# Two tables of expert tiles in a top-2 mixture of experts behind a retention layer, in place of one

## The diff under test

There are two tables. The first has 24 tiles (three groups of 8): full tiles only, from the counts of the first five of the eight groups of batches; it is worked out inside the last group of batches. Its tiles wait only for the rows of those five groups. The router's work and the row scatters of the last groups go into the first two groups of tiles. The second table has the 56 other tiles: the whole count of each expert, rounded up to tiles, less those already used, with the rows counted back from the expert's last row; the fourth group of tiles waits for it and for all rows. Since a tile that is counted back may begin ahead of an expert's first row, the 128 pad rows now stand in front of each region, whose place needs no count, and one transfer at the start writes them. The scaling of the weights goes into the groups of batches, 12 pieces in place of two, the weights of the experts are loaded more evenly, and the transposed tiles use one bank of PSUM in place of two. The loop over the groups of tiles is unrolled. The softmax weights of the two experts are worked out behind the tiles.

```diff
@@ -34,7 +34,11 @@
 PAIRS = TG // 2
 QUAD = 4
 NTG = NT // TG
-ZEROED = 7
+T_EARLY = 3
+NT1 = T_EARLY * TG
+NT2 = NT - NT1
+R_EARLY = 4
+ZEROED = 8
...
-    c[:, C_BASE:C_BASE + E] = np.arange(E) * REG
+    c[:, C_BASE:C_BASE + E] = np.arange(E) * REG + P
...
+        P_XT, P_DOWN = ps[:, 4, :], [ps[:, i, :] for i in (5, 6)]
+        P_CNT = [ps[:, 2, P:P + E], ps[:, 7, 2 * P:2 * P + E]]
+        P_PHASE = [ps[:, 5, 0:2 * NT1], ps[:, 7, 3 * P:3 * P + 2 * NT2]]
...
         def tiles_loop(eng, body):
 
-            for T in range(2):
-                body(T, T % 2)
-            with eng.Fori(1, NTG // 2 - 1) as u:
-                body(u * 2, 0)
-                body(u * 2 + 1, 1)
-            for T in range(NTG - 2, NTG + 2):
+            for T in range(NTG + 2):
                 body(T, T % 2)
...
+        def experts_of(g):
+
+            return (2 * g - 2, 2) if g < 3 else (3 * g - 5, 3)
...
-        def fill(eng, half):
-
-            eng.wait_ge(s["tab"], 3)
-            for row in table(eng, fill_i, half, NULL_ROW - P):
-                eng.dma_start(xg[bass.ds(row, P), :], pad[:, :]).then_inc(s["fills_done"], 16)
...
+            sp.dma_start(phase[:, :], bank_phase).then_inc(s["phase_in"], 16)
+            sp.wait_ge(s["pad_ready"], 2)
+            sp.dma_start(xg[0:NULL_ROW, :].rearrange("(e r) w -> r e w", e=E)[0:P],
+                         pad[:, :].unsqueeze(1).to_broadcast([P, E, ROW])).then_inc(s["pads_done"], 16)
+            sp.dma_start(xg[NULL_ROW:NULL_ROW + P, :], pad[:, :]).then_inc(s["pads_done"], 16)
...
-                e, n = 2 * g - 2, 2 if g < NG - 2 else 6
+                e, n = experts_of(g)
...
-            sp.dma_start(phase[:, :], bank_phase).then_inc(s["phase_in"], 16)
-
-
-            sp.wait_ge(s["pad_ready"], 2)
-            sp.dma_start(xg[NULL_ROW:NULL_ROW + P, :], pad[:, :]).then_inc(s["fills_done"], 16)
-            fill(sp, 0)
+                        (load_mag, load_freq, load_down)[i - 1](g, e, n)
+
             sp.wait_ge(s["tab_ready"], 1)
-            sp.wait_ge(s["fills_done"], 16 * (E + 1))
-            for r in rows_scattered:
-                sp.wait_ge(r, 16 * GRP * K * NG // 2)
+            for r in range(2):
+                sp.wait_ge(rows_scattered[r], 16 * GRP * K * ((R_EARLY + 2 - r) // 2))
+            sp.wait_ge(s["w_scaled"], 2 * (NG - 2))
+            sp.wait_ge(s["pads_done"], 32)
 
             def tiles(T, par):
                 if not t_in(T, 0, NTG):
                     return
+                if isinstance(T, int) and T == T_EARLY:
+                    sp.wait_ge(s["tab_ready"], 2)
+                    for r in rows_scattered:
+                        sp.wait_ge(r, 16 * GRP * K * NG // 2)
...
+                if m == GRP * (R_EARLY + 3) + 2:
+                    pe.wait_ge(s["cnt_taken"], 1)
                 pe.transpose(PK, k, identity).then_inc(s["k_turned"], 1)
+                if m == GRP * (R_EARLY + 3) + 1:
+                    count_chosen(0, R_EARLY)
...
+            def count_chosen(phase_of, R):
+
+                pe.wait_ge(s["macc_copied"], R + 2)
+                pe.matmul(P_CNT[phase_of], ones_b[:, :], macc[:, :], start=True, stop=True).then_inc(s["cnt_done"], 1)
+
+            def turn_phase(phase_of, lo, n):
+
+                pe.wait_ge(s["chosen_done"], phase_of + 1)
+                pe.wait_ge(s["phase_ready"], 1)
+                for c in range(2):
+                    mm = pe.matmul(P_PHASE[phase_of][:, c * n:(c + 1) * n], phase[:, c * P:(c + 1) * P], chosen[:, lo:lo + n],
+                                   start=True, stop=True)
+                mm.then_inc(s["phase_turned"], 1)
...
             groups_loop(pe, body)
-
-
-            pe.wait_ge(s["macc_copied"], NG + 1)
-            pe.matmul(P_CNT, ones_b[:, :], macc[:, :], start=True, stop=True).then_inc(s["cnt_done"], 1)
-
-            pe.wait_ge(s["chosen_done"], 1)
-            pe.wait_ge(s["phase_ready"], 1)
-            for c in range(2):
-                mm = pe.matmul(P_PHASE[:, c * NT:(c + 1) * NT], phase[:, c * P:(c + 1) * P], chosen[:, :], start=True, stop=True)
-            mm.then_inc(s["phase_turned"], 1)
-            pe.wait_ge(s["w_in"], 32 * (NG - 2))
+            pe.wait_ge(s["k_copied"], B)
+            turn_phase(0, 0, NT1)
+            logits(NG - 2)
+
+            pe.wait_ge(s["down_in"], 16 * (NG - 2))
             pe.wait_ge(s["tab_ready"], 1)
-            pe.wait_ge(s["phT_ready"], 1)
+            pe.wait_ge(s["q_copied"], B)
...
                     mag_freq(T, 0)
                     turn_x(T, par, 1)
+                    if isinstance(T, int) and T == 0:
+                        pe.wait_ge(s["x2_done"], B)
                     mag_freq(T, 1)
+                    if isinstance(T, int) and T < 2:
+                        positions(NG - 2 + T)
                     mag_freq(T, 2)
                     mag_freq(T, 3)
-                if t_in(T, 0, NTG - 1):
+                if isinstance(T, int) and T == 0:
+                    turn_xln(NG - 1)
+                    turn_x(1, 1, 0)
+                    logits(NG - 1)
+                elif isinstance(T, int) and T == 1:
+                    pe.wait_ge(s["posb_done"], NG)
+                    count_chosen(1, NG - 1)
+                    turn_x(2, 0, 0)
+                elif t_in(T, 0, NTG - 1) and not (isinstance(T, int) and T == T_EARLY - 1):
                     turn_x(T + 1, 1 - par, 0)
                 if last:
                     old = table(pe, te_i, T - 1, E - 1)
                     down(T - 1, 0, old)
                     down(T - 1, 1, old)
+                if isinstance(T, int) and T == T_EARLY - 1:
+                    turn_phase(1, NT1, NT2)
+                    pe.wait_ge(s["tab_ready"], 2)
+                    turn_x(T + 1, 1 - par, 0)
             tiles_loop(pe, tiles)
...
+            def scale_weights(g):
+
+                act.wait_ge(mf_in[g - 1], 32)
+                e, n = experts_of(g)
+                for k, scale in enumerate((1 / np.pi, 1 / TWO_PI)):
+                    part = wmf[:, :].rearrange("d (e m h) -> d e m h", e=E, m=2)[:, e:e + n, k, :]
+                    act.activation(part, part, ACT.Copy, scale=float(scale)).then_inc(s["w_scaled"], 1)
...
+                    if i == 3 and is_in(G, 2, NG):
+                        scale_weights(G - 1)
+                    if i == 3 and G == 1:
+                        act.wait_ge(s["phase_in"], 16)
+                        act.activation(phase[:, :], phase[:, :], ACT.Copy, scale=float(1 / TWO_PI),
+                                       bias=float((0.1 + np.pi / 2) / TWO_PI)).then_inc(s["phase_ready"], 1)
             groups_loop(act, body)
-
-            act.wait_ge(s["w_in"], 32 * (NG - 2))
-            act.wait_ge(s["freq_in"], 16 * (NG - 2))
-            for k, scale in enumerate((1 / np.pi, 1 / TWO_PI)):
-                part = wmf[:, :].rearrange("d (e m h) -> d e m h", e=E, m=2)[:, :, k, :]
-                act.activation(part, part, ACT.Copy, scale=float(scale)).then_inc(s["w_scaled"], 1)
...
-            act.activation(ratio[:, :], ratio[:, :], ACT.Exp).then_inc(s["ratio_done"], 1)
+            take_xln(NG - 2)
+            copy_rows(NG - 2)
+            normalise(NG - 1)
...
                 act.wait_ge(s["down_done"], 2 * T + h + 1)
+                if par == 1:
+                    act.wait_ge(rows_scattered[0], 16 * GRP * K * NG // 2)
...
                     tanh(T, par, 3)
-                if t_in(T, 0, NTG - 1):
+                if isinstance(T, int) and T == 0:
+                    take_xln(NG - 1)
+                if t_in(T, 0, NTG - 1) and not (isinstance(T, int) and T == T_EARLY - 1):
                     take_x(T + 1, 0)
...
+                if isinstance(T, int) and T == 0:
+                    copy_rows(NG - 1)
...
+                if isinstance(T, int) and T == T_EARLY - 1:
+                    take_x(T + 1, 0)
...
+            def take_counts(k):
+
+                dve.wait_ge(s["cnt_done"], k + 1)
+                dve.tensor_copy(cnt[:, :], P_CNT[k]).then_inc(s["cnt_taken"], 1)
+
+            def whole_tiles():
+
+                dve.wait_ge(s["cnt_taken"], 1)
+                link(dve.tensor_copy(cnt_i[:, :], cnt[:, :]))
+                link(linked().tensor_scalar(nt_i[:, :], cnt_i[:, :], 7, None, ALU.logical_shift_right))
+                link(linked().tensor_copy(ntf[:, :], nt_i[:, :]))
+                link(linked().tensor_tensor_scan(tend[:, :], ntf[:, :], zero16[:, :], 0.0, ALU.add, ALU.add))
+
+            def tiles_used():
+
+                link(linked().tensor_tensor(over[:, :], tend[:, :], ntf[:, :], ALU.subtract))
+                link(linked().tensor_scalar(over[:, :], over[:, :], float(NT1), None, ALU.min))
+                link(linked().scalar_tensor_tensor(out=used[:, :], in0=tend[:, :], scalar=float(NT1), in1=over[:, :],
+                                                   op0=ALU.min, op1=ALU.subtract))
+
+            def tiles_left():
+
+                dve.wait_ge(s["cnt_taken"], 2)
```

(156 more changed lines are left out.)

95 lines of the change are left out of this document (27 added, 68 removed).

## The computation

```python
x = x + retention(layernorm(x), ctx, ctx)          # 16 heads of 8, decay mask per head

scores = einsum('btd,nd->btn', layernorm(x), router_w) + router_bias
topv, topi = top_k(scores, 2)
weights = softmax(topv)
mag = einsum('td,ndh->tnh', fx, bank_mag)          # 16 experts, d = 128, h = 256
freq = einsum('td,ndh->tnh', fx, bank_freq)
hidden = tanh(mag) * cos(softplus(freq) + 0.1 + bank_phase)
out_all = einsum('tnh,nhd->tnd', hidden, bank_down)
out = sum over the two chosen experts of weight * out_all[token, expert]
x = x + rms_norm(out) * norm_w
```

## Where the time went without the edit

| what | value |
|---|---|
| time, median of 3 runs | 409.42 us (409.4 to 409.43) |
| the profiled execution's own time | 406.19 us |
| its span | 404.0 us |
| PE, matmuls | 247.8 us busy, 61% of the span |
| DVE (VectorE) | 280.6 us, 69% |
| ACT (ScalarE) | 224.3 us, 56% |
| POOL (GpSimd) | 237.5 us, 59% |
| chain that ended last | PE 26%, POOL 25%, issue 24%, ACT 8%, DVE 7% |

### Its profile

One profiled execution on the slowest core, in us unless ns is written; L12 is line 12 of the kernel. 1 busy time (PEld: TensorE's weight loads), 2 busy tenths in 40 slices (PEclk: granted clock), 3 DMA queues, 4 the chain that ended last, 5 costly groups with the idle time before them and its releaser, 6 DMA issues.

```text
span 404.0 us, 12256 instructions
## 1 busy us (share of the span) xinstructions
PE 247.8 (61%) x4158; PEld 227.3 (56%) x4159; DVE 280.6 (69%) x727; ACT 224.3 (56%) x444; POOL 237.5 (59%) x244
## 2 busy tenths in 40 slices
PE   0199887887888993110587999998979965000000
PEld 0188777777777872100586889888979955000000
DVE  5369979879786873750049999999989894003991
ACT  1324556545453653520278999999999992103540
POOL 0552553878778777774000578778777777770341
PEclk9999999889887995555599999999999996755555
DMA  7116666665679421341775578766766611106832
GB/s 250 54 35 190 194 184 178 195 186 164 171 203 273 115 73 42 108 95 50 245 246 183 181 259 269 251 199 198 253 194 192 232 32 38 46 7 206 259 89 70
DMA packets 63585, 64.73 MB, mean 160 GB/s; under 512 B 7785, under 2 KB 44944, under 8 KB 63536
## 3 DMA queue, kind: packets, MB, share of 16 engines
q1 hardware_dynamic: 57776, 55.00, 44.4%
q0 software_dynamic: 4608, 8.54, 6.5%
q10 hardware_dynamic: 1152, 0.54, 0.6%
HBM read 31.30 MB, written 12.81 MB: 109 GB/s over the span
## 4 chain that ended last, share of the span: by engine, by line
PE 26%; POOL 25%; issue 24%; ACT 8%; DVE 7%; DMA 3%; SPq 3%; POOLq 2%; DVEq 1%; ACTq 0%
POOL expert_outputs L1153 15%; PE ps L453 8%; POOL routed_rows L1122 4%; PE ps L442 3%; PE ps L554 3%; PE ps L471 2%; PE ps L434 2%; PE ps L433 2%; POOL xid L1161 2%; DVE masked L1084 2%; ACT xn L604 2%; PE ps L484 2%; ACT turned L596 1%; PE ps L467 1%; POOL oid L1167 1%
## 5 line engine op out<-in xcount | busy, mean ns | idle before, releaser
L554 PE MATMUL ps<-xtT,wst 128*128 128x128 f32 x640 | 79.2, 281 | 10.9 <-ACT masked L678 5.5
L1122 POOL DMA_INDIRECT routed_rows<-rowb,slots x64 | 64.5, 1008 | 31.6 <-issue 29.7
L554 PEld LDWEIGHTS ps<-xtT,wst 128*128 128x128 f32 x640 | 75.7, 195 | 13.1 <-issue 6.6
L1153 POOL DMA_INDIRECT expert_outputs<-ob,oid x40 | 48.7, 1217 | 34.2 <-ACT ob L700 19.3
L596 ACT COPY turned<-ps 32x128 f32<-32x128 f32 x128 | 32.9, 257 | 56.3 <-PE ps L434 54.9
L1153 POOL DMA_INDIRECT expert_outputs<-rowb,oid x40 | 46.1, 1153 | 15.2 <-issue 13.3
L563 PE MATMUL ps<-wdn,hb 128*128 x320 | 41.0, 286 | 8.5 <-DVE hb L1038 7.7
L1001 DVE SCALAR_TENSOR_TENSOR ca<-ps,phT 128x512 f32<-128x512 f32 x40 | 27.3, 683 | 26.6 <-PE ps L554 24.7
L563 PEld LDWEIGHTS ps<-wdn,hb 128*128 128x128 f32 x320 | 38.7, 200 | 10.6 <-issue 10.4
L453 PE MATMUL ps<-turned 128*128 128x128 f32 x256 | 41.0, 309 | 5.3 <-issue 4.8
L453 PEld LDWEIGHTS ps<-turned 128*128 128x128 f32 x256 | 35.1, 213 | 7.1 <-issue 5.0
(11 more groups left out here) (128 smaller groups left out, 631.0 us busy)
## 6 DMA issues: line engine op xcount, KB each, us to landing
wst<-wmf SPq DMA_DIRECT2D x80, 256.0 KB
turned<-in_v_blocks SPq DMA_DIRECT2D x32, 256.0 KB, 3.3
xt<-routed_rows SPq DMA_DIRECT2D x80, 66.0 KB
xa<-in_x SPq DMA_DIRECT2D x8, 256.0 KB
masked<-in_ctx SPq DMA_DIRECT2D x16, 128.0 KB
cs<-in_ctx SPq DMA_DIRECT2D x32, 64.0 KB, 4.1
masked<-expert_outputs SPq DMA_DIRECT2D x8, 256.0 KB, 3.0
ca<-expert_outputs SPq DMA_DIRECT2D x8, 256.0 KB, 3.4
```

The costliest lines, as they stand in the source:

```text
L554: mm = pe.matmul(ps[:, 2 * q + k, (2 * i + c) * P:(2 * i + c + 1) * P], wst[p][:, w:w + P], xtT[h][:, (2 * q + i) * P:(2 * q + i + 1) * P] ...
L1122: pool.indirect_dma_start(xg, bass.IndirectOffsetOnAxis(ap=slots[R % 2][:, c:c + 1], axis=0), rowbs[R % 2][:, c * ROW:(c + 1) * ROW], None ...
L1153: pool.indirect_dma_start(yg, bass.IndirectOffsetOnAxis(ap=oid[par][:, t:t + 1], axis=0), ob[par][:, t * P:(t + 1) * P], None, bounds_chec ...
```

## Measured

The edit saved 4.6% of the run time.

| | time, us | ratio to the kernel before |
|---|---|---|
| before | 409.41 median of 4 (406.12 to 409.43) | |
| after | 393.09 median of 4 (388.52 to 395.51) | 0.9539 (95% interval 0.9444 to 0.9634) |

The change makes the kernel faster: by 16.3 us from median to median, and by 18.9 us by the ratio (409.41 x 0.0461). The ratio leaves out two of the four executions after, 395.21 and 395.51 us, which count as slow, and sets the mean of the other two, 389.7 us, against the mean of the four before, 408.6 us. The profiled execution after took 395.51 us, with a span of 393.7 us; that of before took 406.19 us.

What follows compares the result with a forecast made beforehand. The prediction took waits for one table and all row scatters, then GpSimd's output scatters, to bound the kernel. The fourth group's outputs near 240 instead of 269 us leave 29 us: 409.4 - 29 = 380 us, between 370 and 391.

Steps and rivals of the forecast that it cites:

- the first tiles: Three groups of tiles start early: first magnitude matmul at about 161 us, bound by the normalisation and the load chain.
- the batches: Groups of batches: weight scaling inside them, with pad writes at the start, may cost a few us.
- the unrolled loops: Loops over tile groups: unrolled, they may return as much as pad writes and weight scaling cost, a few us.
- the fourth group: First tile group on the second table: starts near 211 us, outputs near 240 us against 269 us before.
- Row scatters: GpSimd's row scatters: not shortened, but moved into its idle stretch, ending by about 192 us.
- First output: First tiles' output: with some 6 us for the selection inside these tiles, at 196 instead of 226 us.
- Second table: Table for the later tiles: needs all rows and counts, put at 201 us.
- the other side: Second table late behind a crowded VectorE stops all engines some 30 us before the fourth group: about 413 us; slower, chance 0.04.
- The halt itself: Ahead of the fourth group: the step from last row scatter to first matmul, 10.1 us in the kernel before.
- what follows runs at GpSimd's pace: Behind the fourth group's outputs: GpSimd sets the pace, the tail is as before, so 29 us stay.
- The pad writes: Start of the kernel: with weight scaling inside the batches they may cost a few us.

## Looking back

### Why the prediction was right in direction, and its gain too large

The forecast was 380 us, between 370 and 391 us; measured were 393.09 us in the median, 2 us above the range, or 390.5 us by the ratio of 0.9539 to the kernel before, 0.5 us inside it. The kernel is faster, as forecast, but by 16 to 19 us and not by 29. The range holds by the ratio, and barely, though a step of the forecast missed.

**The main cause.** Three groups of tiles start right behind the last batch, while the rows of the last groups are still being chosen and scattered: the first magnitude matmul came at 170.3 in place of 197.5 us, 12.0 in place of 48.0 us behind the last batch. Of these 36 us, 32.0 are left when ScalarE copies the first results, 24.5 at the first output scatter, 19.3 at the fourth group's and 19.2 at the last output scatter (194.0 in place of 213.2 us behind the last batch). Two runs show where part of the loss lies. With four groups of tiles in the first table, so that the second is ready one group before its use, the last output scatter came 6.3 us earlier; with the slots of the seventh group of batches worked out ahead of the tiles, 3.8 us; with both, 10.1 us. These kernels took 384.7, 388.7 and 382.6 us, against 391.8 us for the changed kernel beside them. So a halt in front of the fourth group of tiles cost about 6 us, and late row scatters about 4 us. The other 6.7 of the 16.8 us lost no run gave back; the first tiles alone, which now run beside the selection, take 4.0 us longer to their first results. With both edits the last output scatter stood 29.3 us earlier than before. That this equals the gain forecast is chance, as the forecast had neither edit.

**Right in time, half right in cause: the first tiles.** The forecast put the first matmul at 161 us, 11.5 us behind the last batch of the kernel before, bound by the last normalisation and the load chain. Measured: 12.0 us behind the last batch. The load chain is what bound it: the rows of the fifth group of batches landed at 159.3 us, the loads went out behind them, and the matmul waited last for its weights. The normalisation ended at 167.4 us, and ScalarE then stood idle for 1.4 us before its next step, so it was close but did not bind.

**A small term missed: the batches.** The 9 us by which the first matmul was later on the clock arose in the batches. The forecast let the added work there cost a few us and be made good by the unrolled loops. About 2.5 us of the 9 are the change's own: three variants of the changed kernel with nearly the same work in the batches, traced in executions without further delay, have VectorE's mask of the last batch at 152.0 to 152.2 us, against 149.5 before, and 1.7 to 2.7 us of that come in the last group of batches, where the first table is worked out. The other 6 us, which the profiled execution of the change had (158.3 us), two more of the six traces with the new batches show at 156.9 and 157.3 us; what starts them is not settled. In the three traces that have them TensorE's mean granted clock is 0.84 to 0.89 between 45 and 60 us (1 is the full 2.4 GHz), where the kernel before has 1.00; yet the kernel with the pad writes moved behind the first loads had 0.79 there and still reached that mask at 152.0 us.

**The step that failed: when the row scatters, the second table and the fourth group come.** The forecast let the row scatters end by 192 us, had the second table at 201 and the fourth group's outputs at 240 us. Measured: 209.2, 217.8 and 260.1 us. Counted from the last batch they are 8, 8 and 11 us late. (The 240 us were set against 269 us before, which is the copy of the output indices; the fourth group's first scatter started at 270.7 us.)

- Row scatters. It was assumed that they fill GpSimd's idle stretch. But the slots of the seventh group of batches are worked out inside the first tile group and those of the eighth inside the second, so GpSimd waited 9.1 us for the first of them. The 16 scatters also took 20.6 us of busy time beside a busy VectorE, against 16.5 us before, when VectorE was busy for about half of the time (11.1 of 23 us from 165 to 188 us).
- First output. The forecast allowed 6 us for the selection inside the tiles, and that was enough: ScalarE copied the first results 31.3 us behind the first matmul, against 27.3 before, 4.0 us more. But GpSimd, which takes its work in order, came to them 8.9 us later (210.5 against 201.6 us), when the last row scatter was out; before, 1.4 us later.
- Second table. The forecast gave it 40 us from the first matmul, and named a crowded VectorE only as the way to end on the other side. From 190 to 220 us VectorE was 98% busy (29.4 of 30 us), with the tiles' own work, the selection and the table, and the table's last write came 47.5 us behind the first matmul.
- The halt itself was in the forecast with 10.1 us ahead of the fourth group's first matmul, and measured 8.9 us (217.8 to 226.7 us); what it did to the group ahead of it was not. VectorE's last steps for the third group stand behind its first step for the fourth, so the third group's outputs waited as well, and GpSimd was idle for 7.7 us. With the table needed one group later both waits went, and the last output scatter came 6.3 us earlier.

**Right: what follows runs at GpSimd's pace.** From the fourth group's first output scatter to the last scatter of all it took 92.2 us, against 92.0 before. GpSimd waited for no other engine's results there: 0.30 us lie between scatters, and about 1 us at the start of a group but for one of 2.45 us. The unrolled loops returned nothing that shows in this stretch.

**The pad writes: no cost seen at the last batch.** With them first the first mask came 2.4 to 2.8 us later than with them moved behind the first loads, but VectorE's mask of the last batch came at 152.0 us in that run, as in the kernel that has them first and the seventh group's slots ahead of the tiles (152.0). As the two traces differ in granted clock on the way, this is a sign and no proof.

**The other side** was named rightly, a second table late enough to stop the engines, but it cost about 6 us and not 30.

### What to carry to other kernels

When work is started before its inputs are all there, look at what the later part of those inputs now runs beside: here the choice and scatter of the last rows moved into the busiest stretch of VectorE and in front of the outputs in GpSimd's queue. Cut the early part so large that the second part's table is ready one whole group before it is needed; a halt in an engine that works in order also holds up the group ahead of it. Compare traces from an event behind the part that varies from run to run, here the last batch, and the loss shows by stage.

### What the runs showed of the hardware

- An indirect scatter of GpSimd took 0.97 us in nearly every case while VectorE was all but idle (the eighth group before: 9.9 us for its eight), and 0.97 to 1.68 us beside a VectorE that was 98% busy (12.1 us for the same eight). With the seventh group's slots worked out ahead of the tiles, that group's eight fell into a stretch in which VectorE was 57% busy in place of 94%, and took 8.1 us of busy time in place of 10.6. The Trainium skill's "GPSIMD Engine Reference", section 1 "Specifications", says that GpSimd's interfaces to SBUF are shared with VectorE and contend with some of its instructions. The longer scatters agree with that, but the other engines' work differed too, and no run here changes VectorE's work alone.
- One write of 1,056 KB of pads at the start took 7.1 us to land, and VectorE's first mask came 2.4 to 2.8 us later than with that write moved behind the first loads; at the last batch's mask no difference was left (152.0 us in that run, and 152.0 us in one with the write first).
